# First slots in an order of their own, keys read in eight half-size buffers, weights loaded later and split on two engines

**Profiler page.** The page is one execution under the profiler, slowest core; times in us unless marked ns, Lnnn a source line. Parts: engine busy times, 40 slices in busy tenths (PEclk is TensorE's granted clock), DMA queues, the critical chain, the costliest instruction groups (busy, mean ns, idle before and its releaser), DMA issues.

```text
span 1373.8 us, 55771 instructions
## 1 busy us (share of the span) xinstructions
PE 1253.5 (91%) x25344; PEld 972.8 (71%) x25344; DVE 948.8 (69%) x2166; ACT 748.3 (54%) x1483; POOL 563.5 (41%) x873
## 2 busy tenths in 40 slices
PE   0047899999999999999999999999999999999997
PEld 0035677777777777777777777777777777777775
DVE  1573567777777777777777767777767777777675
ACT  1335565556555555566555565665555565665531
POOL 0043455444444344444443454444444454444421
PEclk9977899999999999999999999999999999999999
DMA  7400000000000000000000000000000000000000
GB/s 219 160 1 16 18 18 26 26 24 5 25 26 26 26 26 26 26 18 10 26 26 26 26 25 26 26 10 18 26 26 26 26 26 26 26 3 25 10 18 16
DMA packets 40093, 40.72 MB, mean 30 GB/s; under 512 B 4016, under 2 KB 39600, under 8 KB 39856
## 3 DMA queue, kind: packets, MB, share of 16 engines
q1 hardware_dynamic: 34432, 33.56, 7.8%
q10 hardware_dynamic: 5424, 3.59, 0.9%
HBM read 28.75 MB, written 8.39 MB: 27 GB/s over the span
## 4 chain that ended last, share of the span: by engine, by line
PE 88%; DVE 4%; ACT 2%; ACTq 1%; POOL 1%; issue 1%; DMA 1%; DVEq 0%
PE ps L1169 15%; PE ps L1171 12%; PE ps L1170 12%; PE ps L1200 10%; PE ps L1215 7%; PE ps L1242 6%; PE ps L1234 6%; PE ps L1208 5%; PE ps L1163 4%; PE ps L1185 4%; PE ps L1225 2%; DMA c_chunk<-in_ctx 1%; DVE hk L1016 1%; PE ps L1422 1%; PE ps L1337 1%
## 5 line engine op out<-in xcount | busy, mean ns | idle before, releaser
L730 DVE SCALAR_TENSOR_TENSOR z<-ps,gate,z 128x256 f32<-128x256 f32 x512 | 247.2, 483 | 135.2 <-PE ps L1171 124.7
L1169 PE MATMUL ps<-we_hi,h_hi 128*128 128x512 f32 x512 | 224.4, 438 | 2.1 <-DVE z L730 1.1
L1171 PE MATMUL ps<-we_hi,h_lo 128*128 128x512 f32 x512 | 203.2, 397 | 0.0
L1170 PE MATMUL ps<-we_lo,h_hi 128*128 128x512 f32 x512 | 202.4, 395 | 0.6 <-issue 0.5
L1200 PE MATMUL ps<-qf,kf 64*128 64x256 f32 x1024 | 149.6, 411 | 6.8 <-POOL qf L330 5.5
L1169 PEld LDWEIGHTS ps<-we_hi,h_hi 128*128 128x128 f32 x512 | 96.8, 189 | 32.0 <-issue 10.8
L1200 PEld LDWEIGHTS ps<-qf,kf 64*128 64x128 f32 x1024 | 90.9, 191 | 37.1 <-issue 21.6
L410 POOL TENSOR_TENSOR x<-o_x,x_in 128x512 f32<-128x512 f32 x32 | 41.1, 1283 | 185.4 <-DVE o_x L933 185.4
L1242 PEld LDWEIGHTS ps<-v_t,p_t 32*32 32x32 f32 x8192 | 83.2, 107 | 42.7 <-issue 42.0
L1215 PE MATMUL ps<-att,v 128*32 128x256 f32 (+1 forms) x2048 | 111.5, 333 | 1.9 <-DVE att L866 1.5
L1171 PEld LDWEIGHTS ps<-we_hi,h_lo 128*128 128x128 f32 x512 | 96.8, 189 | 23.2 <-issue 0.7
(11 more groups left out here) (212 smaller groups left out, 3109.9 us busy)
## 6 DMA issues: line engine op xcount, KB each, us to landing
c_chunk<-in_ctx SPq DMA_DIRECT2D x8, 1024.0 KB, 5.4
x_in<-in_x SPq DMA_DIRECT2D x32, 256.0 KB, 3.4
c_in<-in_ctx SPq DMA_DIRECT2D x32, 256.0 KB, 3.2
out<-z SPq DMA_DIRECT2D x32, 256.0 KB, 2.5
stage<-in_L_ffn_We ACTq DMA_DIRECT2D x2, 1024.0 KB, 8.0
stage_q<-in_L_ffn_Wq ACTq DMA_DIRECT2D x1, 256.0 KB, 9.2
stage_u<-in_L_ffn_Wup ACTq DMA_DIRECT2D x2, 128.0 KB, 5.6
stage_b<-in_L_ffn_bup ACTq DMA_DIRECT2D x1, 256.0 KB, 6.1
```

The lines of the kernel that those rows point to most:

```text
L730: return dve.scalar_tensor_tensor(out=z[e % 2][:, t, :], in0=ps[:, bank, ex % 2 * D:(ex % 2 + 1) * D], scalar=gate[:, t, ex:ex + 1], in1=z ...
L1169: pe.matmul(out, a_hi(c), b_hi(c), start=(c == 0), stop=False)
L1170: pe.matmul(out, a_hi(c), b_lo(c), start=False, stop=False)
L1171: last = pe.matmul(out, a_lo(c), b_hi(c), start=False, stop=(c == C - 1))
```

**Timings so far.**

| | us |
|---|---|
| median of 3 runs (1381.17 to 1386.51) | 1382.37 |
| profiled execution: its own time | 1375.59 |
| profiled execution: span | 1373.8 |
| TensorE busy / VectorE / ScalarE / GpSimd | 1253.5 / 948.8 / 748.3 / 563.5 |
| TensorE busy in 0 to 60 us is under 1.1; in 80 to 100 us (granted clock 0.50) | 9.12 |
| in 100 to 120 us (0.75) / 120 to 140 (0.82) | 12.09 / 18.23 |
| in 140 to 160 us (0.69) / 160 to 180 (0.97) | 15.96 / 19.09 |
| VectorE on the weights: from 75.42 to | 95.45 |
| square of one chunk on ScalarE | 1.91 |

**Task.**

```python
# B=32, L=256, D=256, 16 heads of 16, m=64 features, 8 experts
# 1. x = x + tanh(g0) * performer(layernorm(x), ctx, ctx)      (causal, linear attention)
proj = (q or k) * D**-0.25 @ random_features
k_stab = max over ALL batches, tokens and heads of (-0.5 * sum(k*k))
q' = exp(proj_q) + 1e-4
k' = exp(-0.5*sum(k*k) + proj_k - k_stab) + 1e-4
out_l = q'_l . sum_{i<=l} k'_i v_i^T / (q'_l . sum_{i<=l} k'_i)
# 2. x = x + tanh(g1) * ffn(layernorm(x))
h = rmsnorm(x, gamma1); q = h@Wq+bq; k,v = split((h@Wdown+bdown)@Wup+bup)
att = softmax over heads g of (q_h . k_g) / 4, for each token
x = x + (att @ v) @ Wo + bo
h2 = rmsnorm(x, gamma2); gate = softmax(h2@Wg+bg)
x + sum_e gate_e * (h2 @ We[e])
```

**Modification.** Keys come in 16 chunks of two batches with eight buffers, and the first batch's x and keys are loaded ahead of them. Weight loads move from ScalarE's queue ahead of the pass to SyncE's queue behind it. ScalarE makes the high part of each weight (with gamma), VectorE the low part in one operation, in two pieces (projections; experts), which stand inside the first slots. The minimum is taken in two steps. The operations of batches 0 to 3 that belong to the first slots stand in hand-made lists, one for each engine, and the slot loop leaves out what has been done; waits are adapted to that order, and many batch signals are split into several semaphores.

```diff
-CH = 4
+CH = 2
 CHUNKS = NB // CH
+CHUNK_BUFFERS = 8
...
 def per_batch(step):
+    begun = [0]
+    def run(b):
+        if 0 <= b < NB and b == begun[0]:
+            begun[0] += 1
+            step(b)
...
 # SyncE
+            load_x_(0)
+            load_c_(0)
             for c in range(CHUNKS):
-                if c >= 2:
-                    sp.wait_ge(*ctx_dve.at("sum", c - 2))
+                if c == CHUNK_BUFFERS:
+                    load_x_(1)
+                    load_c_(1)
+                if c >= CHUNK_BUFFERS:
+                    sp.wait_ge(*ctx_dve.at("sum", c - CHUNK_BUFFERS))
...
+            sp.dma_start(stage_q[:, :, :], wq_d.rearrange("(c p) n -> p c n", p=P)).then_inc(*wq_in.up(0))
+            # then the other weights and biases, Wg, and We in two transfers (before: act.dma_start)
...
 # GpSimd
+            q_r_(0); masks(); q_r_(1); stabilizer()
+            pk1_(0); pk2_(0); pk0_(0); pq1_(0); pq0_(0); pq2_(0); pk3_(0); pq3_(0)
+            values(0); m00_(0); m01_(0); m10_(0); m11_(0); attended(0)
+            pk2_(1); pk0_(1); g_r_(0); pk1_(1)
...
 # ScalarE
+            def projections_high():
+                act.wait_ge(*gammas_in.at(0))
+                act.wait_ge(*wq_in.at(0))
+                for c in range(C):
+                    last = act.activation(wq_hi[:, c, :], stage_q[:, c, :], ACT.Copy, scale=gamma1[:, c:c + 1])
+                last.then_inc(*wa_act.up("wq"))
...
+            def experts_high():
...
+                act.wait_ge(*we_in.at(0))
+                for c in range(C):
+                    last = act.activation(we_hi[:, c, :], stage[:, c, :], ACT.Copy, scale=gamma2[:, c:c + 1])
+                last.then_inc(*wb_act.up("we"))
...
+            small_loads(); square(0); square(1); gates(); k_high(0); square(2); x_normal(0)
+            # square(3) to square(15), with q_high(0) and x_normal(1) among them
+            h_hi_(0); h_rows(0); ek1_(0); ek2_(0); ek0_(0); eq1_(0); eq0_(0); eq2_(0); ek3_(0); eq3_(0)
+            x001_(0); x010_(0); x000_(0); x011_(0); q_high(1); h_hi_(1); k_high(1); x100_(0); nt0_(0)
+            x101_(0); x110_(0); x111_(0); h_rows(1); nt1_(0); h_hi_(2); projections_high(); ek1_(1)
...
+            x000_(1); x001_(1); d_hi_(0); experts_high(); x010_(1); x011_(1); q_apart(0)
...
 # VectorE
-            for n in range(-1, 0):
-                slot(n)
-            weights()
-            for n in range(NB + 3):
-                slot(n)
+            def rest(lo, src, hi, gamma):
+                for c in range(C):
+                    last = dve.scalar_tensor_tensor(out=lo[:, c, :], in0=src[:, c, :], scalar=gamma[:, c:c + 1],
+                                                    in1=hi[:, c, :].bitcast(F32), op0=ALU.mult, op1=ALU.subtract)
+                return last
...
+            # key_sums(0) to (15), with q_bn_(0), k_low(0), q_bn_(1), feature_weights(), q_low(0), least_of_most()
+            least(); half_norms_less("less0", 0, 1); half_norms_less("less", 1, NB)
+            h_lo_(0); y00_(0); y01_(0); h_lo_(1); k_low(1); q_low(1); y10_(0); y11_(0); den_(0)
+            numerators_over(0); g_bn_(0); projections_low(); ht_low(0); q_bn_(2); d_lo_(0); h_lo_(2)
+            bqq_(0); bkv0_(0); q_turned(0); bkv1_(0); y01_(1); k_turned(0); y00_(1); experts_low()
+            y10_(1); k_low(2); y11_(1); smax_(0); ssub_(0); v_turned(0); den_(1)
...
+            for n in range(-1, NB + 3):
+                slot(n)
 # TensorE
+            keys_turned(0); queries_turned(0); h_tr_(0); fk_(0); fq_(0); X00_(0); queries_turned(1)
+            X01_(0); Y0_(0); keys_turned(1); X10_(0); av0_(0); av1_(0); X11_(0); Y1_(0); h_tr_(1)
+            av2_(0); av3_(0); nt_t_(0); fk_(1); fq_(1); hn_turned(0); X00_(1); dn_(0); qq_(0); kv0_(0)
...
```

More of the change, by code:

```diff
@@ L116, in build @@
         hk = sb("hk", [P, NB * T, H])
-        hk_min, hk_col, stab = sb("hk_min", [P, 1]), sb("hk_col", [P, 1]), sb("stab", [P, 1])
-        early = ExitStack()
+        hk_min, hk_col, stab = sb("hk_min", [P, 2]), sb("hk_col", [P, 1]), sb("stab", [P, 1])
         def sb_early(name, shape):
             return early.enter_context(nc.sbuf_tensor(name, shape, F32))
[L125 to L133, removed]
         bn6g, mvg = sb("bn6g", [P, T, 6]), sb("mvg", [P, T, 2])
@@ L139, in build @@
         down = sb("down", [P, L], F32R)
+        with ExitStack() as early:
+            stage_q, stage_o = sb_early("stage_q", [P, C, D]), sb_early("stage_o", [P, C, D])
+            stage_d = sb_early("stage_d", [P, C, 2 * R])
+            stage_u, stage_b = sb_early("stage_u", [P, 2 * D]), sb_early("stage_b", [P, 2 * D])
+            stage_f = sb_early("stage_f", [P, P])
         qkv = sb("qkv", [P, T, 3 * D])
@@ L145, in build @@
         p_bd, p_t = sb("p_bd", [P, 32, T, H]), sb("p_t", [P, 32, 32])
+        with ExitStack() as early:
+            stage, stage_g = sb_early("stage", [P, C, E * D]), sb_early("stage_g", [P, C, P])
         o_tok, o_n = sb("o_tok", [P, HD, T, H]), sb("o_n", [P, T, D])
@@ L171, in build @@
         v1 = sb("v1", [P, T, H, 32])
-        qf, kf = ([sb(f"{n}f{b}", [P, PAIRS, L]) for b in range(2)] for n in "qk")
+        qf, kf = [sb("qf0", [P, PAIRS, L])], [sb("kf0", [P, PAIRS, L])]
+        with ExitStack() as early:
+            c_chunk = [sb_early(f"c_chunk{n}", [P, CH * T, D]) for n in range(CHUNK_BUFFERS)]
+        qf.append(sb("qf1", [P, PAIRS, L]))
+        kf.append(sb("kf1", [P, PAIRS, L]))
         att = sb("att", [P, 2, 4, 3 * P])
@@ L176, in build @@
         o_x = sb("o_x", [P, T, D])
-        ctx_in, x_load, c_load = transfer("ctx_in", 2), transfer("x_load", 2), transfer("c_load", 2)
+        ctx_in, x_load, c_load = transfer("ctx_in", CHUNK_BUFFERS), transfer("x_load", 2), transfer("c_load", 2)
         store = transfer("store", 2)
@@ L212, in build @@
-            signal("p1_act", "x100 x110 x111 x101 nt1"),
+            signal("r0_act", "ek2 eq3"),
+            signal("r0_act_b", "ek1 eq0 eq2"),
+            signal("r0_act_c", "ek3"),
+            signal("r0_act_d", "ek0 eq1"),
+            signal("r0_pool", "pk2 pk3"),
+            signal("r0_pool_b", "pq0 pq3"),
+            signal("r0_pool_c", "pk1 pq1 pq2"),
+            signal("r0_pool_d", "pk0"),
+            signal("p0_pe", "X00 X01 Y0 av0 av1"),
+            signal("p0_dve", "y00"),
@@ new lines, in build @@
+            signal("p0_dve_b", "y01"),
+            signal("p0_act", "x000 x011 nt0"),
+            signal("p0_act_b", "x001 x010"),
+            signal("p0_pool", "v1"),
+            signal("p0_pool_b", "m00 m01"),
+            signal("p1_pe", "X10 X11 Y1 av2 av3 nt_t"),
+            signal("p1_dve", "y11 den_s den_d den o_x"),
+            signal("p1_dve_b", "y10"),
+            signal("p1_act", "x100 x111 nt1"),
+            signal("p1_act_b", "x110"),
+            signal("p1_act_c", "x101"),
@@ L432, in slot @@
                 attended(n)
[L434 to L441, removed]
@@ new lines, in stabilizer @@
+            def stabilizer():
+                pool.wait_ge(*stab_dve.at("col"))
+                pool.partition_all_reduce(stab[:, :], hk_col[:, :], P, bass.bass_isa.ReduceOp.max
+                                          ).then_inc(*stab_pool.up("stab"))
+            q_r_(0)
+            masks()
+            q_r_(1)
+            stabilizer()
+            pk1_(0)
+            pk2_(0)
+            pk0_(0)
+            pq1_(0)
+            pq0_(0)
+            pq2_(0)
+            pk3_(0)
+            pq3_(0)
@@ new lines, in _ @@
+            values(0)
+            m00_(0)
+            m01_(0)
+            m10_(0)
+            m11_(0)
+            attended(0)
+            pk2_(1)
+            pk0_(1)
+            g_r_(0)
+            pk1_(1)
+            pq1_(1)
+            pq0_(1)
+            pq3_(1)
+            pk3_(1)
+            pq2_(1)
+            values(1)
+            m00_(1)
+            m01_(1)
+            m10_(1)
+            q_r_(2)
+            m11_(1)
+            yb_(0)
+            attended(1)
+            pk1_(2)
@@ L445, in _ @@
+            g_r_(1)
+            pk0_(2)
+            pq1_(2)
+            pq0_(2)
+            out_normal(0)
+            pk2_(2)
+            pk3_(2)
+            pq3_(2)
+            pq2_(2)
+            m00_(2)
+            m01_(2)
+            values(2)
+            z0_(0)
+            second_scale(0)
+            q_r_(3)
+            m10_(2)
+            m11_(2)
+            yb_(1)
+            attended(2)
             for n in range(-1, NB + 3):
@@ L706, in _, with small_loads @@
-            for n in range(8):
-                act.dma_start(stage_f[HD * n:HD * (n + 1), M * (n % 2):M * (n % 2 + 1)], rf_d).then_inc(*rf_in.up(0))
-            for c in range(CHUNKS):
+            def small_loads():
+                act.wait_ge(*w_dve.at("zero_f"))
+                for n in range(8):
+                    act.dma_start(stage_f[HD * n:HD * (n + 1), M * (n % 2):M * (n % 2 + 1)], rf_d).then_inc(*rf_in.up(0))
```

(373 more changed lines are left out.)

372 lines of the change are left out of this document (238 added, 134 removed).

**Estimate beforehand.** TensorE was taken to bound the kernel once full, leaving only the first 200 us to change. Savings of 28 (keys), 8 (reduction to first product) and 10 us (weights) sum to 46: 1382 - 46 = 1336 us, range 1322 to 1350.

**Effect.** The edit saved 3.1% of the run time.

The changed kernel took 1341.95 us (median of four runs, 1334.31 to 1344.52) against 1382.05 us for the kernel before: a ratio of 0.9694 (95% interval 0.9648 to 0.9741), 40.1 us less. The profiled executions differ by 31.0 us (1373.8 to 1342.8 us of span); the profiled one was the slowest of the changed kernel's four, while the kernel before was profiled in an execution of 1375.59 us, faster than all four behind its median.

A forecast was written before the change was run, and what follows sets the result against it.

The forecast's parts named there:

- What bounds it: Whole kernel: TensorE bounds it once full; only the first 200 us, where TensorE waits, can win or lose.
- Pass over the keys: Kernel start up to the reduction over partitions: transfers set the pace, reduction at about 35.5 us instead of 63.2, 28 us saved.
- From the reduction to the first product: Reduction to first feature product on keys and queries: 19.2 us become some 11 with normalization done ahead, 8 us saved.
- Weights: First batches: VectorE's 20 us on weights, split with ScalarE and placed later, leave about 10 us; 10 us saved.
- The sum, 46 us: Whole kernel: savings of 28, 8 and 10 us together, taking 1382 us to 1336 us.
- the third term: Weight work in batches 0 and 1, split between ScalarE and VectorE and placed later: 10 us saved.

**Why the prediction was right, and where it was not.**

**What bounds it: right.** It said that TensorE is full once the slots run and only the first 200 us can change. From the first store on the commonest slot of both kernels takes 38.27 us, and the whole gain is there at the first store: 227.5 us before, 183.8 after.

**The main cause.** TensorE reaches full work earlier because the pass over the keys ends 21.1 us earlier (reduction over partitions at 42.1 instead of 63.2 us), batch 0 needs 7.8 us less from there to its first product of keys and queries, and the stretch behind it is 14.8 us shorter. The buffers are the largest single piece: with two half-size buffers instead of eight the reduction went back to 60.4 us and the kernel gained 21.4 us instead of 40.1; with the eight buffers alone, nothing else changed, it gained 18.9 us.

**Pass over the keys, forecast 28 us: 21.1, and the engine that sets the end was named wrong.** The step said that transfers set the pace, because one sum of 1.15 us is shorter than the 1.6 us of a half chunk's transfer. The transfers did nearly as said: they were to be over at 32 us, the last chunk was there at 34.4, and its square ended at 35.5. But VectorE, with 24 us of its own work in that stretch and 13 us of waits in its fixed order (8.9 for ScalarE's copy of the first keys, 4.0 for the second batch's x), ended the last sum at 41.4. With two of its operations moved behind sums the reduction started at 39.4 us. There VectorE started at 11.0 us, when the first square was done, worked 24.1 us and still waited some 4. The forecast compared one operation with one transfer, and not the engine's whole list, from its start behind the first square, with all transfers.

**What it hadn't named: ScalarE's queue.** It took the weights' transfers as bytes behind the keys. With them back on ScalarE's queue ahead of the squares, the first square started at 25.1 us instead of 8.7, the reduction 9.9 us later, and the kernel gained 27.3 us instead of 40.1. ScalarE, which also computes, spent 16.4 us on issuing them, and its first eight squares then waited for no transfer: the issuing and not the bytes made them late.

**From the reduction to the first product, forecast 8 us: 7.8.** Right in its mechanism too: with the normalization done ahead, 19.2 us became 11.4, with GpSimd still silent for 7.45 us after its reduction and then five passes of 0.7 us. With the eight buffers alone, where the normalization still comes behind the reduction, it stayed at 20.6 us. That step was not changed by itself.

**Weights, forecast 10 us: 14.8 in that stretch, and for another reason.** It said that 20 us of VectorE's time, in front of the first batches, would shrink to 10 and move. With the weights made in front again, still by two engines, the first store came 0.5 us later and the kernel gained 39.95 us: the place is worth nothing that shows. With all parts made by VectorE alone it came 3.0 us later, and TensorE idled 19.7 us in that stretch instead of 16.9. Of the 14.8 us only 7.5 are idle time of TensorE that went (24.4 to 16.9); the other 7.3 are the same matmuls at a higher granted clock (0.91 instead of 0.81), and 5.4 us of such a gain appear with the eight buffers alone, where neither weights nor order were touched. So about 3 us belong to the split, some 4 or 5 to the order of the first slots (what is left of the 7.5, not tried alone), and the rest to the clock. The forecast had no term for the order and none for the clock.

**The sum, 46 us: 43.65 at the first store, 40.1 in the median.** That 6.9 us too much for the keys and 4.8 too little for the third term nearly cancel is luck: about half of the third term came from a clock that it didn't name. What was missing is a step behind the first store, where the profiled execution gave 11.8 us back: 6.9 us of it is busy time of TensorE, whose clock fell to 0.50 five times instead of once, and 4.9 us is idle time, as stalls in its small products were more and longer. This is partly a matter of the single execution. Over the changed kernel's four runs the mean granted clock went from 0.982 (1344.5 us) to 0.987 (1334.3 us), and the kernel before was profiled in an execution that was 5.6 us or more faster than each of its four timed ones, which is why the profiled pair differs by 31.0 us and the medians by 40.1. It may not be chance alone: the stretch to the 28th store took 1044.8 and 1046.7 us, with one fall each, in the two kernels that keep the old lists and semaphores, and 1048.3 to 1058.5 us, with two to six, in the six that have the new ones, one profile of each. Whether the new waits or the order bring stalls and falls stays open, as no run changed them alone.

**What to carry to other kernels.**

Before saying that transfers set the pace of a loading phase, add up all that the consuming engine does in it, in its order: one operation that waits for something late holds up every sum behind it. Transfers issued on an engine that computes cost that engine their issuing time: some 16 us here. And when a pipeline is full behind its start, measure at a fixed event of the steady part (here the first store) as well as at the end: behind it stalls and falls of the clock moved the same work by up to 13.7 us between kernels, and can hide or fake a gain of that size.

**What the runs showed of the hardware.**

- TensorE's clock fell from full to 0.50 in the middle of a full pipeline. A stall of 0.7 to 1.3 us in small matmuls (32 by 32 by 16), with nothing waited for that the profile shows, came ahead of each of the 24 falls in eight profiles, but 38 other stalls of 0.6 to 1.3 us had none behind them. A slot in which a fall began took 40.3 to 42.3 us instead of 38.27, one with a stall alone up to 40.9. The Trainium skill, "TensorE: Matmul & The Clock Gate", Part 1: The HAM clock gate, states that the throttled state is the default, that activity releases it, and that the monitor runs free of the kernel's start, so that what is cold varies between runs. The traces fit that: stalls in much the same slots of eight kernels were followed by between 1 and 6 falls, and the changed kernel's four runs had mean granted clocks of 0.982 to 0.987.
- The stretch from first product to first store had the same matmuls and the same idle time in the kernel before (24.4 us) and with the eight buffers alone (24.5), and yet differed by 5.4 us of busy time at a granted clock of 0.81 and 0.91.
- GpSimd did nothing for 7.45 us after its reduction over partitions (6.72 in the kernel before, 7.15 with the eight buffers alone), with no waiting that the profile shows. In the changed kernel the first key features that it works on were there 2.3 us before it went on (47.64 against 49.94 us).
